# Four graph-attention layers: two units of a layer side by side, and a layer's last unit in three

## The chip, the cores and the metric

The kernel runs on one core of a Trainium2 chip. A core has TensorE (PE in the profile; PEld is its loading of weights), VectorE (DVE), ScalarE (ACT), GpSimd (POOL) and SyncE (SP), which all run their own list of instructions in order and wait for each other by semaphores; SP's queue and POOL's queue issue the transfers. The metric is the time of one execution in microseconds (us), the median of several.

## The reference: what is computed

There are 8192 nodes with 128 features and an adjacency matrix of 8192 x 8192 zeros and ones, of which few are ones; the first rows hold by far the most. Four graph-attention layers run one after the other, each on the whole result of the one before:

```
h = relu(layernorm(x)) @ W                  # per node
s_src, s_dst = h @ a_src, h @ a_dst         # per node (4 heads in the last layer)
e[i,j] = leaky_relu(s_src[i] + s_dst[j])    # where adj[i,j] is 1
x[i] += f(softmax_j(e[i,:]) @ h)
```

f is nothing in layers 0 and 1. In layer 2 attention below a threshold of the row's sum is dropped, the rest is scaled by the number of neighbours, h is added, and ELU is applied; layer 3 has four heads of 32 features and ELU.

## The kernel before

**First part, once.** The adjacency matrix is loaded and turned into lists of edges (up to 866.74 us in the profile). The change leaves it as it is.

**The layers.** The edges of 128 nodes (a tile) are held in chunks of 128 edges; there are 333 chunks. `UNITS` joins tiles to units of work: unit 0 is the hub (tile 0, 34 chunks), units 1 to 7 are one tile each (15, 12, 10, 9, 8, 8 and 7 chunks), 8 to 15 two tiles (14, 12, 12, then 10 chunks), 16 to 25 four tiles (16 chunks five times, 14, then 12 four times). Four tiles are a quad, and `QUAD_DONE` says after which unit a quad's nodes are all done. For each unit of a layer:

- POOL gathers the rows of the edges' targets from `tables[l]` in DRAM, one indirect transfer per chunk (L969), into a ring of 79 chunks (70 in layer 3, whose rows are longer). It waits with `s_summed_piece` until the unit that holds the place has been summed. In layers 0 to 2 the first unit that needs the hub's places is unit 4; in layer 3 it is unit 3.
- SP streams two matrices of each chunk, `turned` and `owners`, two units ahead (`stream_owners`, L809 and L812). The owners' ring holds 48 chunks, and those of unit 1 lie where the hub's were, so SP waits for the hub's weighing (`s_weighted`) before it loads them, and unit 1's `place` on PE waits for them.
- DVE `by_place` (L1629, L1637 in layer 3) spreads the targets' scores; PE `place` (L1093, L1098) sorts them by node; DVE `row_shift` (L1675 to L1690) finds each node's largest; PE `spread` (L1110) brings it back to the edges; DVE `edge_scores` (L1701 to L1709) and ACT `edge_exponent` (L1370) make the weights.
- In layer 2 alone `drop_small`: DVE splits the weights in three (L1718 to L1725), PE `sum_weights` (L1121) sums them, DVE works out the least weight that stays (L1728 to L1744), PE `spread_least` (L1132) brings it to the edges, DVE drops what is below (L1746, L1748).
- DVE `weigh` (L1757) multiplies the gathered rows by the weights; PE `sum_rows` (L1149) sums them by node, two matmul instructions of a chunk, from a float32 copy of `turned` that ACT makes (`widen`, L1344).
- DVE `combine_rows` (L1777, L1780, L1770) adds the sums to x; in layers 2 and 3 ACT `elu_parts` and DVE `elu_rows` (L1788, L1791) follow.
- When a quad is done, its nodes are made ready for the next layer: `node_stats`, `node_rstd`, `node_normal`, `node_transpose` (L608), `node_relu`, `node_product` (L627), `node_copy` (L644), `node_split` (L670 to L679), and SP saves the quad's 512 rows to the next table (`save_table`, L769).

Each engine's list is written out by hand as a loop over u, a turn per unit, with one unit's steps from `by_place` to `sum_rows` all in one turn; `combine_rows` of a unit stands in the next turn, behind the new unit's `by_place`. The first gather of a layer waits for all of the table, with the mean row (`table<-hbar_row`) last. DVE and PE therefore hand one unit to and fro:

```
DVE: by_place(u), combine_rows(u-1), row_shift(u), elu_rows(u-1), edge_scores(u), drop_small(u), weigh(u)
PE:  place(u), spread(u), sum_weights(u), spread_least(u), sum_rows(u)
```

## Time and profile before

| | |
|---|---|
| median of 3 runs | 2804.38 us (2799.55 to 2808.15) |
| the profiled execution | 2809.29 us, its span 2807.5 us |
| edge lists, before the first gather | 866.74 us |
| layer 0, first gather to the next layer's first | 452.54 us |
| layer 1 | 466.26 us |
| layer 2 | 578.16 us |
| layer 3, to the end of the span | 443.80 us |
| busy of the span: DVE, POOL, PE, ACT | 61%, 60%, 50%, 34% |

The span is the profiler's time from the first to the last instruction. A layer's time runs from its first gather to that of the next, since POOL's first gather of a layer waits for the whole table. No engine is busy most of the time: the shares are averages, and which engine a stage waits for has to be read stage by stage.

### The profile page before, as it was taken

What the parts mean: (1) busy time and instruction counts of PE and PEld (TensorE: products, weight loads), DVE (VectorE), ACT (ScalarE), POOL (GpSimd) and SP (SyncE); (2) the same over time, 40 slices, a digit from 0 to 9 for tenths busy, and PEclk for the clock granted to TensorE, in tenths of its full rate; (3) what the DMA queues carried; (4) which work ended last, traced back from release to release, by engine and by line L of the source; (5) the groups of instructions that cost most, each with busy time, mean ns of one, the idle gap of its engine ahead of it and who ended that gap; (6) DMA issues with size and microseconds to landing.
All of it is one profiled execution on the core that took longest, in us unless ns stands there. A gap on an engine that the chain in (4) does not pass through costs nothing.

```text
span 2807.5 us, 59587 instructions
## 1 busy us (share of the span) xinstructions
PE 1412.9 (50%) x23450; PEld 1305.7 (47%) x23450; DVE 1724.0 (61%) x5414; ACT 967.0 (34%) x2028; POOL 1698.4 (60%) x2121
## 2 busy tenths in 40 slices
PE   0266454544442655554455555255555544666554
PEld 0266444444431545454355554254455544555554
DVE  6979999999992454453244545235545453576555
ACT  6467778888871112121011122011111221012121
POOL 1276555555546777773777775477747502777774
PEclk9999999999999866665666567566656665677766
DMA  8679999999983444442434443243433312444442
GB/s 295 234 307 376 363 377 406 397 383 399 407 330 91 107 122 129 113 113 80 103 98 104 133 101 88 81 108 94 105 87 96 92 37 72 101 119 123 142 115 72
DMA packets 166509, 498.34 MB, mean 178 GB/s; under 512 B 32424, under 2 KB 100256, under 8 KB 148816
## 3 DMA queue, kind: packets, MB, share of 16 engines
q1 hardware_dynamic: 119024, 404.83, 39.3%
q0 software_dynamic: 47200, 89.64, 14.6%
q8 instruction: 187, 3.06, 0.4%
q14 instruction: 98, 0.80, 0.1%
HBM read 450.01 MB, written 44.34 MB: 176 GB/s over the span
## 4 chain that ended last, share of the span: by engine, by line
DVE 28%; PE 28%; POOL 18%; issue 15%; ACT 5%; DMA 5%; SPq 1%; DVEq 0%; ACTq 0%; POOLq 0%
POOL arena L969 15%; PE AG L1149 14%; DVE arena L1553 9%; DVE arena L1757 5%; ACT arena L1269 3%; DMA owner_dram<-arena 3%; PE AG L1014 3%; PE D L1098 2%; DVE z L598 2%; PE D L1110 2%; DMA arena<-in_adj 1%; DVE stats L575 1%; PE PT L1014 1%; POOL arena L917 1%; POOL arena L937 1%
## 5 line engine op out<-in xcount | busy, mean ns | idle before, releaser
L969 POOL DMA_INDIRECT arena<-table,columns x1332 | 1259.3, 945 | 662.8 <-issue 411.0
L1149 PE MATMUL AG<-arena 128*128 128x129 f32 (+2 forms) x2664 | 535.5, 388 | 238.3 <-DVE arena L1757 238.0
L1553 DVE FIND_INDEX8 arena<-ones,arena 128x8 uint32<-128x136 bf16 (+15 forms) x592 | 637.6, 1080 | 0.0
L1149 PEld LDWEIGHTS AG<-arena 128*128 128x128 f32 x2664 | 512.3, 297 | 256.8 <-DVE arena L1757 256.8
L1269 ACT ACTIVATE arena<-arena 128x896 bf16<-128x896 int32 (+17 forms) x656 | 511.8, 863 | 60.2 <-DMA arena<-in_adj 42.8
L937 POOL TENSOR_SCALAR arena<-iota_row,arena 128x128 bf16<-128x128 f32 x333 | 196.1, 607 | 160.9 <-DMA owner_dram<-arena 158.7
L1014 PE MATMUL AG<-arena 128*128 128x3 bf16 x5960 | 172.1, 167 | 80.6 <-issue 46.7
L1014 PEld LDWEIGHTS AG<-arena 128*128 128x128 bf16 x5960 | 167.2, 105 | 92.5 <-issue 48.3
L1757 DVE TENSOR_TENSOR arena<-arena,PT 128x1536 f32<-128x1536 f32 (+6 forms) x104 | 193.5, 1861 | 21.2 <-ACT arena L1370 20.3
L917 POOL TENSOR_SCALAR arena<-arena,first 128x544 bf16<-128x544 f32 (+9 forms) x63 | 119.9, 1903 | 131.9 <-ACT first L1282 131.4
L1110 PE MATMUL D<-hs,arena 128*128 128x2 bf16 (+1 forms) x3996 | 121.2, 166 | 152.7 <-DVE hs L1690 152.7
L1110 PEld LDWEIGHTS D<-hs,arena 128*128 128x128 bf16 x3996 | 112.4, 102 | 165.4 <-DVE hs L1690 165.4
L1344 ACT ACTIVATE arena<-arena 128x1536 f32<-128x1536 bf16 (+5 forms) x112 | 163.6, 1464 | 53.7 <-PE AG L1149 53.7
L608 PE MATMUL ZT<-ident,z 128*128 128x128 f32 x256 | 71.1, 433 | 174.6 <-DVE z L598 127.8
L1369 ACT ACTIVATE PT<-arena 128x12 f32<-128x12 f32 (+13 forms) x78 | 15.2, 195 | 403.3 <-DVE arena L1709 402.8
L644 ACT ACTIVATE hs<-HN 128x260 f32<-128x260 f32 (+1 forms) x64 | 25.2, 393 | 364.3 <-PE ZT L627 364.3
L1093 PE MATMUL D<-slot_mask,ident_b 128*128 128x16 bf16 (+3 forms) x252 | 47.2, 187 | 204.9 <-issue 204.8
L670 DVE CAST hs<-hs 128x8 bf16<-128x8 f32 (+1 forms) x64 | 12.9, 202 | 213.6 <-ACT hs L644 211.9
L1654 DVE CUSTOM_DVE_ANT_0 arena<-D,arena 128x512 f32<-128x512 f32 (+1 forms) x63 | 41.4, 662 | 159.3 <-PE D L1084 147.1
L1098 PE MATMUL D<-arena 128*128 128x16 bf16 (+3 forms) x3588 | 137.0, 188 | 0.0
L1084 PE MATMUL D<-ident,arena 128*128 128x128 f32 x238 | 59.0, 409 | 147.4 <-DMA arena<-table,columns 108.4
L1359 ACT ACTIVATE arena<-arena 128x512 f32<-128x512 f32 (+2 forms) x52 | 24.2, 465 | 316.0 <-DVE arena L1770 193.3
(165 smaller groups left out, 2387.2 us busy)
## 6 DMA issues: line engine op xcount, KB each, us to landing
arena<-in_adj SPq DMA_DIRECT2D x128, 2048.0 KB, 11.1
arena<-table,columns POOLq DMA_INDIRECT x1332, 2.6
table<-hs SPq DMA_DIRECT2D x48, 270.0 KB
arena<-turned_dram SPq DMA_DIRECT2D x28, 384.0 KB
arena<-owner_dram SPq DMA_DIRECT2D x28, 384.0 KB
arena<-turned_dram SPq DMA_DIRECT2D x20, 512.0 KB
arena<-owner_dram SPq DMA_DIRECT2D x20, 512.0 KB
arena<-turned_dram SPq DMA_DIRECT2D x24, 320.0 KB
```

Of the source, the lines that this page charges most:

```text
L608: op = nc.tensor.transpose(ZT[:, i * P:(i + 1) * P], z[:, i, :], ident[:, :])
L917: pool.tensor_scalar(onehot[:, piece.item % 2, 0:wide], slot_numbers[:, HUB_SHIFT - SHIFT:HUB_SHIFT - SHIFT + wide], first[:, piece.item:p ...
L937: op = pool.tensor_scalar(turned_st[:, b % 2, c * P:(c + 1) * P], iota_row[:, :], listed_of(PIECES[j])[:, blk.chunk - PIECES[j].at + c, 2: ...
L969: pool.indirect_dma_start(out=rows[0:n, c, :], out_offset=None, in_=tables[l], in_offset=bass.IndirectOffsetOnAxis(ap=columns[0:n, unit.ch ...
L1014: op = nc.tensor.matmul(region[:, c, :], mark[:, at:at + P], of[:, k, :], start=k == 0, stop=k == n - 1)
L1098: op = nc.tensor.matmul(into, turned_chunk(l, unit, c), keyed[:, at:at + nh * K], start=False, stop=c == last and j == 2)
L1110: op = nc.tensor.matmul(into[:, c * 2 * nh:(c + 1) * 2 * nh], owner_chunk(l, unit, c), hs_parts[:, t, at:at + 2 * nh], start=j == 0, stop= ...
L1149: op = nc.tensor.matmul(AG[:, 256 * (t % 4):256 * (t % 4) + wide], turned32[n % 2][:, (c - cs[0]) * P:(c - cs[0] + 1) * P], rows[:, c, 0:w ...
L1269: op = nc.scalar.activation(into[:, at:at + wide], held[:, lo:lo + wide], ACT.Sign)
L1344: nc.scalar.activation(turned32[n % 2][:, 0:len(cs) * P], turned[:, at:at + len(cs) * P], ACT.Copy)\
L1553: op = nc.vector.max_index(where[:, i % 2, r, :], ones[:, 0:8], flags[i % 2][:, places[r]:places[r] + bounds[r + 1] - bounds[r] + 8])
L1757: nc.vector.tensor_tensor(by_head, by_head, weights, ALU.mult).then_inc(s_weighted, 1)
```

## The change

In every turn the engines now work on two units. Turn u has the new unit's `by_place`, `place`, `row_shift`, `spread` and `edge_scores`, and between them the weighing and the sums of unit u - 1; what uses the sums (`combine_rows`, ELU, a quad's nodes) is of unit u - 2, so a layer has NU + 2 turns and not NU + 1. `sum_rows` comes in three parts (a quarter, a half and a quarter of the chunks; the hub's three pieces) that PE does between the new unit's steps. `node_add` and `node_split` stand at the end of a turn. `drop_small` falls into three: `split_weights` and `least_weights` stay with the new unit, and the dropping itself comes in the next turn, ahead of `weigh`. The last unit of four tiles becomes three units, of tiles 60 and 61, 62, and 63 (6, 3 and 3 chunks). SP saves a quad's table rows and the results of a unit a turn or two later. No operation is left out, and the order of the gathers on POOL is the same.

```diff
-GROUPING = [[t] for t in range(8)] + [[t, t + 1] for t in range(8, 24, 2)] + [list(range(t, t + 4)) for t in range(24, 64, 4)]
+GROUPING = [[t] for t in range(8)] + [[t, t + 1] for t in range(8, 24, 2)] + [list(range(t, t + 4)) for t in range(24, 60, 4)] + [[60, 61], [62], [63]]
...
+SUM_PARTS = [TURN_PIECES[unit.u] if unit.hub else
+             [range(0, unit.chunks // 4), range(unit.chunks // 4, 3 * unit.chunks // 4), range(3 * unit.chunks // 4, unit.chunks)]
+             for unit in UNITS]
...
# SP
-                        elif unit.u - 1 in QUAD_DONE:
-                            save_table(l + 1, QUAD_DONE[unit.u - 1])
+                        elif unit.u - 3 in QUAD_DONE:
+                            save_table(l + 1, QUAD_DONE[unit.u - 3])
...
# PE
-                    for u in range(NU + 1):
-                        quad = QUAD_DONE.get(u - 1) if l < 3 else None
+                    for u in range(NU + 2):
+                        quad = QUAD_DONE.get(u - 2) if l < 3 else None
+                        summed = UNITS[u - 1] if 0 < u <= NU else None
                         if u < NU:
                             place(l, UNITS[u])
+                        if summed:
+                            sum_rows(l, summed, 0)
+                        if u < NU:
                             spread(l, UNITS[u])
+                        if summed:
+                            sum_rows(l, summed, 1)
+                        if u < NU and l == 2:
+                            sum_weights(l, UNITS[u])
                         if quad is not None:
                             node_transpose(pe, l + 1, quad)
-                        if u < NU:
-                            if l == 2:
-                                sum_weights(l, UNITS[u])
-                                spread_least(l, UNITS[u])
-                            sum_rows(l, UNITS[u])
+                        if summed:
+                            sum_rows(l, summed, 2)
+                        if u < NU and l == 2:
+                            spread_least(l, UNITS[u])
                         if quad is not None:
                             node_product(pe, l + 1, quad)
...
# DVE
-                        if late is not None:
-                            node_add(dve, l + 1, late)
-                            node_split(dve, l + 1, late)
                         if u == 0:
                             hub_biggest(l)
                         elif u < NU:
                             by_place(l, UNITS[u])
-                        if u:
-                            combine_rows(l, UNITS[u - 1])
+                        if u >= 2:
+                            combine_rows(l, UNITS[u - 2])
+                        if 0 < u <= NU:
+                            if l == 2:
+                                drop_small(l, UNITS[u - 1])
+                            weigh(l, UNITS[u - 1])
                         if u < NU:
                             row_shift(l, UNITS[u])
...
                         if u < NU:
                             edge_scores(l, UNITS[u])
+                            if l == 2:
+                                split_weights(l, UNITS[u])
                         if quad is not None:
                             node_normal(nc.vector, l + 1, quad)
-                        if u < NU:
-                            if l == 2:
-                                drop_small(l, UNITS[u])
-                            weigh(l, UNITS[u])
+                        if late is not None:
+                            node_add(dve, l + 1, late)
+                            node_split(dve, l + 1, late)
+                        if u < NU and l == 2:
+                            least_weights(l, UNITS[u])
```

**PE, layer 2, one turn.** Before, unit 18 (16 chunks): the last of the places (L1093, L1098), the spread (L1110), the transposes of a quad (L608), the sums of weights (L1121), the spread of the least (L1132), the sum of the rows (L1149) and the quad's product (L627).

```order
L1098 MATMUL D<-arena 128x16 x12
L1110 MATMUL D<-hs,arena 128x2 x48
L608 MATMUL ZT<-ident,z 128x128 x4
L1121 MATMUL D<-arena 128x2 x48
L1132 MATMUL D<-arena 128x1 x48
L1149 MATMUL AG<-arena 128x128 x16
L627 MATMUL HN<-wext,z_t 128x136 x2
```

The same place of a turn of the changed kernel; its line numbers stand some lines further (L1157 is `sum_rows`, L1116 the spread, L1127 and L1138 the two of the weights), and L1157 is of the unit before.

```order
L1104 MATMUL D<-arena 128x16 x12
L1157 MATMUL AG<-arena 128x128 x4
L1116 MATMUL D<-hs,arena 128x2 x48
L1157 MATMUL AG<-arena 128x128 x8
L1127 MATMUL D<-arena 128x2 x48
L611 MATMUL ZT<-ident,z 128x128 x4
L1157 MATMUL AG<-arena 128x128 x4
L1138 MATMUL D<-arena 128x1 x48
L630 MATMUL HN<-wext,z_t 128x136 x2
```

The 16 chunks of sums that stood in one piece at the end of the turn now stand in three pieces of 4, 8 and 4, each in front of a step that PE used to wait for.

**DVE, layer 2, the seam of two turns.** Before: the last of the least weights (L1744), the dropping (L1746, L1748), the weighing (L1757), the node's split (L636 to L679; L670 stands for three more), and only then the next unit's `by_place` (L1629).

```order
L1744 TENSOR_TENSOR arena<-arena 128x4
L1746 TENSOR_TENSOR arena<-arena,D 128x16
L1748 TENSOR_TENSOR PT<-arena 128x16
L1757 TENSOR_TENSOR arena<-arena,PT 128x16x128
L636 TENSOR_TENSOR z_total<-z_total,z_sum 128x1
L670 CAST hs<-hs 128x4x8
...
L1629 TENSOR_TENSOR arena<-PT,arena 128x768
L1780 SCALAR_TENSOR_TENSOR arena<-AG,arena,hs 128x128 x4
L1675 TENSOR_REDUCE arena<-D 128x4
```

The changed kernel at the same seam (L1763 is the last of the least weights, L1645 `by_place`, L1805 `combine_rows`, L1782 `weigh`, L1691 the start of `row_shift`):

```order
L1763 TENSOR_TENSOR arena<-arena 128x4
L1645 TENSOR_TENSOR arena<-PT,arena 128x768
L1805 SCALAR_TENSOR_TENSOR arena<-AG,arena,hs 128x128 x4
L1771 TENSOR_TENSOR arena<-arena,D 128x16
L1773 TENSOR_TENSOR PT<-arena 128x16
L1782 TENSOR_TENSOR arena<-arena,PT 128x16x128
L1691 TENSOR_REDUCE arena<-D 128x4
```

`by_place` of the new unit and `combine_rows` of the unit two back now stand between the least weights and the dropping, and the weighing stands ahead of `row_shift`.

**PE, layer 3, the hub and unit 1.** Before: the hub's spread (L1110 x102), the hub's sums (34 chunks), then unit 1's places (128 columns for four heads).

```order
L1110 MATMUL D<-hs,arena 128x8 x102
L1149 MATMUL AG<-arena 128x132 x34
L1093 MATMUL D<-slot_mask,ident_b 128x128
L1098 MATMUL D<-arena 128x128 x45
L1110 MATMUL D<-hs,arena 128x8 x45
```

The changed kernel:

```order
L1116 MATMUL D<-hs,arena 128x8 x102
L1099 MATMUL D<-slot_mask,ident_b 128x128
L1104 MATMUL D<-arena 128x128 x45
L1157 MATMUL AG<-arena 128x132 x12
L1116 MATMUL D<-hs,arena 128x8 x45
L1157 MATMUL AG<-arena 128x132 x22
```

The hub's sums moved behind unit 1's places, and 22 of their 34 chunks behind unit 1's spread too. On DVE the hub's weighing likewise moved behind unit 1's `by_place`.

## Rows read from the trace of the kernel before

**Rows 1.** Busy time by engine in each layer (stretch, length, engines, granted clock, DMA).

```profile
core 0: us, PE busy (x) PEld busy (x) DVE busy (x) ACT busy (x) POOL busy (x), PEclk, DMA share, GB/s
866.74:1319.28 452.54, 234.97 (x2853) 216.21 (x2853) 195.57 (x720) 83.15 (x179) 314.09 (x334) 0.71 0.42 113
1319.28:1785.54 466.26, 236.64 (x2853) 218.28 (x2853) 212.45 (x768) 76.45 (x176) 313.62 (x333) 0.64 0.40 104
1785.54:2363.70 578.16, 292.36 (x4851) 275.00 (x4851) 266.92 (x1136) 104.65 (x228) 315.01 (x333) 0.62 0.33 85
2363.70:2807.50 443.80, 249.16 (x2761) 231.97 (x2761) 257.61 (x563) 76.10 (x156) 316.53 (x333) 0.67 0.42 109
```

**Rows 2.** POOL in order of time, each layer's first gather: start, length, [idle before].

```profile
866.74 1.20 POOL L969 DMA_INDIRECT arena<-table,columns  x1 [7.35 <-issue]
...
1319.28 0.96 POOL L969 DMA_INDIRECT arena<-table,columns  x1 [37.24 <-DMA table<-hbar_row]
...
1785.54 0.96 POOL L969 DMA_INDIRECT arena<-table,columns  x1 [51.41 <-DMA table<-pad_row]
1786.81 0.95 POOL L969 DMA_INDIRECT arena<-table,columns  x1 [0.31 <-issue]
...
2363.70 0.96 POOL L969 DMA_INDIRECT arena<-table,columns  x1 [127.66 <-DMA table<-hbar_row]
...
2780.53 0.91 POOL L969 DMA_INDIRECT arena<-table,columns  x1 [0.30 <-issue]
```

**Rows 3.** POOL's waits in layer 2: for what, us in total, times, longest.

```profile
POOL arena L969 <- PE AG L1149: 35.2, 3, 15.3
```

**Rows 4.** Timeline, layer 2, one turn of 16 chunks with a quad, selected.

```profile
2183.11 0.95 DVE L1629 TENSOR_TENSOR arena<-PT,arena 128x768 bf16<-128x768 f32 x1
2187.09 1.44 PE L1110 MATMUL D<-hs,arena 128*128 128x2 bf16 x48 [1.43 <-DVE hs L1690]
2192.51 1.47 PE L1121 MATMUL D<-arena 128*128 128x2 bf16 x48
2194.92 1.44 PE L1132 MATMUL D<-arena 128*128 128x1 bf16 x48 [0.94 <-DVE arena L1741]
2196.83 2.29 DVE L1757 TENSOR_TENSOR arena<-arena,PT 128x2048 f32<-128x2048 f32 x1
2199.18 6.74 PE L1149 MATMUL AG<-arena 128*128 128x128 f32 x32 [2.82 <-DVE arena L1757]
2206.94 0.40 ACT L644 ACTIVATE hs<-HN 128x272 f32<-128x272 f32 x1 [13.50 <-PE ZT L627]
```

**Rows 5.** Busy time in that turn, and in two turns of 10 chunks.

```profile
2183.11:2208.70 25.59, 14.42 (x240) 13.80 (x240) 12.41 (x52) 5.45 (x12) 15.19 (x17) 0.60 0.37 91
2024.99:2061.00 36.01, 19.06 (x296) 18.07 (x296) 17.92 (x82) 6.72 (x17) 16.71 (x19) 0.62 0.31 80
```

**Rows 6.** Timeline, layer 3, the hub's weighing to unit 1's spread.

```profile
2418.56 4.69 DVE L1757 TENSOR_TENSOR arena<-arena,PT 128x4352 f32<-128x4352 f32 x1 [0.60 <-ACT arena L1370]
2423.31 9.78 PE L1149 MATMUL AG<-arena 128*128 128x132 f32 x68 [6.61 <-DVE arena L1757]
...
2431.96 6.29 DVE L1637 TENSOR_TENSOR arena<-PT,arena 128x1920 bf16<-128x1920 f32 x3 [8.71 <-DMA arena<-table,columns]
...
2438.41 5.01 PE L1098 MATMUL D<-arena 128*128 128x128 bf16 x45
...
2440.19 0.95 POOL L969 DMA_INDIRECT arena<-table,columns  x1 [0.30 <-issue]
...
2444.87 1.36 PE L1110 MATMUL D<-hs,arena 128*128 128x8 bf16 x45 [1.46 <-DVE hs L1690]
```

**Rows 7.** DMA issues: KB each, us from issue to landing.

```profile
arena<-in_adj SPq DMA_DIRECT2D x128, 2048.0 KB, 11.1
...
arena<-in_adj SPq DMA_DIRECT2D x1, 256.0 KB, 2.8
```

**Rows 8.** Timeline, layer 0: the hub's sums, and unit 4's first gather.

```profile
923.66 10.27 PE L1149 MATMUL AG<-arena 128*128 128x129 f32 x68 [6.16 <-DVE arena L1757]
...
955.78 0.94 POOL L969 DMA_INDIRECT arena<-table,columns  x1 [0.30 <-issue]
```

**Rows 9.** Timeline, ends of layers: layer 0's last `combine_rows`; the last store.

```profile
1305.06 1.13 DVE L1777 SCALAR_TENSOR_TENSOR xs<-AG,arena,xs 128x128 f32<-128x128 f32 x4
...
2803.80 0.38 SPq L817 DMA_DIRECT2D out_x<-xs  x1
```

More of the change, by code:

```diff
@@ L840, in _ @@
                     else:
-                        save_x(UNITS[-1])
+                        for unit in UNITS[-3:]:
+                            save_x(unit)
                 sp.wait_ge(s_out, 16 * NU)
@@ L1134, in spread_least, with sum_rows @@
                 op.then_inc(s_least_spread, 1)
[L1136 removed]
+            def sum_rows(l, unit, part):
                 g, wide = l * NU + unit.u, F if l == 2 else F + HEADS[l]
[L1138 to L1151 removed]
+                rows, cs = rows_of(l, unit), SUM_PARTS[unit.u][part]
+                n = turn_piece(l, unit.u, part if unit.hub else 0)
+                first = cs[0] if unit.hub else 0
+                if part == 0:
+                    pe.wait_ge(s_weighted, g + 1)
+                    if due(banks_before(unit)):
+                        pe.wait_ge(s_sums_read, l * NU + banks_before(unit))
+                if part == 0 or unit.hub:
+                    pe.wait_ge(s_turned32, n + 1)
+                for i, t in enumerate(unit.tiles):
+                    mine = unit.chunks_of(i)
+                    for c in cs:
+                        if c in mine:
+                            op = nc.tensor.matmul(AG[:, 256 * (t % 4):256 * (t % 4) + wide],
+                                                  turned32[n % 2][:, (c - first) * P:(c - first + 1) * P],
+                                                  rows[:, c, 0:wide], start=c == mine[0], stop=c == mine[-1])
+                if part == 2 or unit.hub:
                     op.then_inc(s_summed_piece, 1)
@@ L1427, in _ @@
                 for l in range(LAYERS):
-                    for u in range(NU + 1):
-                        quad = QUAD_DONE.get(u - 1) if l < 3 else None
+                    for u in range(NU + 2):
+                        quad = QUAD_DONE.get(u - 2) if l < 3 else None
                         if u < NU:
@@ L1709, in edge_scores, with split_weights @@
                 nc.vector.tensor_scalar(e, e, 0.0, None, ALU.min).then_inc(s_edge, 1)
-            def drop_small(l, unit):
-                u, C, nt = unit.u, unit.chunks, len(unit.tiles)
+            def split_weights(l, unit):
+                u, C = unit.u, unit.chunks
                 g = l * NU + u
-                bank = D[g % 2]
                 w = rows_of(l, unit)[:, :, F]
-                sums = bank[:, 384:384 + 2 * nt].rearrange("p (t g) -> p t g", g=2)
                 dve.wait_ge(s_edge_exp, g + 1)
@@ L1726, in drop_small, with least_weights @@
                                         ALU.subtract).then_inc(s_weight_parts, 1)
+            def least_weights(l, unit):
+                u, nt = unit.u, len(unit.tiles)
+                g = l * NU + u
+                sums = D[g % 2][:, 384:384 + 2 * nt].rearrange("p (t g) -> p t g", g=2)
                 dve.wait_ge(s_sums, u + 1)
@@ L1916, in _ @@
                 for l in range(LAYERS):
-                    for u in range(NU + 1):
-                        quad = QUAD_DONE.get(u - 1) if l < 3 else None
-                        late = QUAD_DONE.get(u - 2) if l < 3 else None
-                        if late is not None:
-                            node_add(dve, l + 1, late)
-                            node_split(dve, l + 1, late)
+                    for u in range(NU + 2):
+                        quad = QUAD_DONE.get(u - 2) if l < 3 else None
+                        late = QUAD_DONE.get(u - 3) if l < 3 else None
                         if u == 0:
```

43 lines of the change are left out of this document (18 added, 25 removed).

## The prediction

> **What bounds the kernel now.** I read first the busy time by layer [rows 1], then POOL's timeline at each layer's start [rows 2], since a layer begins with a gather that waits for all of the last one. POOL does 333 gathers in a layer, about 0.95 us each with 0.3 us between two, 1.25 us apart [rows 2]. The first gather of layer 0 starts at 866.74, and the last ends at 1319.28 - 37.24 = 1282.04: 415.3 us. In the same way layer 1 takes 414.9 (1319.28 to 1785.54 - 51.41) and layer 3 417.7 (2363.70 to 2780.53 + 0.91). Layer 2 takes 450.5 (1785.54 to 2236.04), of which 35.2 are three waits until old units have been summed [rows 3], so 415.3 as well without them. Three layers are thus gathers without a hole, and what follows the last gather is a tail: 37.2, 51.4, 127.7 and 26.1 us (the last: 2807.5 - 2781.44). The reader is to see that a layer is 415 us of gathers plus a tail, and that no change to DVE's or PE's order can take more than the tails and the 35.2.
>
> The tail of layer 2 is long since its units fall behind the gathers. A turn of 16 chunks takes 25.6 us (2183.11 to 2208.70), where its gathers take 16 x 1.25 = 20.0. DVE is busy for 12.4 of it and PE for 14.4 [rows 5]: the two work by turns. While PE sums for 6.7 us DVE waits, and the product, ACT's copy and the split still come before the next `by_place`; while DVE finds and drops the least weights PE waits 0.94 and 2.82 [rows 4]. Two turns of 10 chunks take 36.0 for 25.0 of gathers, with DVE busy for 17.9 and PE for 19.1 [rows 5].
>
> **The change, part by part.** Added or removed work is next to nothing: the same matmuls and elementwise work, two more units a layer (some 20 small DVE instructions each). Moved: the sums beside the next unit.
>
> *Length of a turn in layer 2.* DVE becomes the chain. Its busy 12.4 stays; of the waits there remain the spread of the least (1.44 and a hand-over, say 1.7) with nothing but `by_place` and `combine_rows` beside it, and hand-overs to PE and ACT around the spread and the exponent, say 1.5 together. That gives 12.4 + 1.7 + 1.5 = 15.6, or 14 if `by_place` covers the first. PE's own 14.4 lies beside it; if no wait of one fell beside the other it would be some 18. All are under 20.0: the turn now waits for its gathers. For two turns of 10 chunks the same sum gives 17.9 + 2 x 2.5 = 23 against 25.0, a close fit. If it is 10% off, a few us of lag gather over units 5 to 15 and are made up in units 16 to 20, with 4 to 5 us to spare in each; a ring of 79 chunks holds such a lag without a stop of POOL. So the 35.2 go and layer 2's gathers take 415.3.
>
> *The weights on TensorE.* The granted clock in layer 2 averages 0.62 [rows 1], between the levels 1.2 and 2.4 GHz, so more than half of the time is at the lower, and the turn with 6.74 us of sums had 0.60 [rows 5]. Smaller bursts with waits between them can only bring the sums to the lower level throughout. The Trainium skill (TensorE: Matmul & The Clock Gate, HAM oscillation — how this bites in real kernels) says that idle gaps between bursts drop the clock and that bursts should be kept together, which speaks against cutting the sums in three. Going by it the 6.74 us would be nearer 7.5 and PE's 14.4 nearer 16, still below 20.0; by the rows the sum is the same. What it would change is the small units' close fit, which the range carries.
>
> *The hub.* Here the new order costs. The hub's weighing stood right behind its exponent and now stands behind unit 1's `by_place`, which waits for unit 1's gathers. And PE sums the hub only after `place(1)`, which waits for owners that SP may load only once the hub is weighed. In layer 3 [rows 6]: unit 1's gathers are issued by 2440.19 less 12 x 1.25 for unit 2, about 2425; with 2 us to land `by_place(1)` starts at 2427 (it was 2431.96 with the owners' transfers in its way) and takes 6.29, so the weighing starts at 2433.3, 14.7 later than 2418.56. Then come the owners, 480 KB: 256 KB landed in 2.8 us and 2048 KB in 11.1 [rows 7], so 3.8 in proportion. Then 5.0 for the places and 1.4 for the spread, all ahead of the end of the sums. The sums' end goes from 2433.1 by 14.7 + 3.8 + 5.0 + 1.4 = 24.9 to 2458. Unit 3's gathers need the hub's places of the ring and would start at 2440.2: **POOL stops for 18 us**, and since from there on every turn of layer 3 is shorter than its gathers, all 18 arrive at the end. The bounds are 10 (gathers landing later hide nothing, but faster owners and sums at the higher clock save 8) and 25. In layer 0 the same step costs: `by_place(1)` ready at about 930, 1.7 long, so the weighing starts 12.7 later; 3.8 for owners, 1.3 and 1.3 for places and spread, which have 32 columns and not 128. 933.9 + 19 = 953, and unit 4's gathers, the first that need the place, start at 955.78 [rows 8]: hidden by 3 us. Layer 1 is alike. In layer 2 the hub was weighed late anyway (after its own least weights), but the sums of unit 1's weights now stand ahead of the hub's last piece: I take a stop of 1.5, 0 to 6.
>
> *The tails.* In layer 0 unit 25's `by_place` came 6 us after its gathers had landed; it now comes at once, but a unit passes through two more turns. With G the end of the last gather: the three last units' gathers land 5.6 before, 1.9 before and 1.9 after G. The turn of unit 25 still weighs 12 chunks, shifts, does a quad's nodes and a late split: 9 us, from G - 5.6 to G + 3.5. Unit 26's turn has the same quad work and 6 chunks: 9, to 12.7. Unit 27's: 5, to 17.8. Then weighing and summing 3 chunks, 2, to 20, `combine_rows` and the last quad. From there the steps are those of before: 1305.06 to 1319.28 is 14.2 [rows 9], less 0.8 for one tile in place of four: 13.4. Tail 20 + 13.4 = **33.5** in place of 37.2. Layer 1 has a split that is 1.2 longer at each of four places: **38.5** in place of 51.4. Layer 2's turns each add the dropping, ELU, the split of weights and the least weights: 13.4, 12.4, 9 and 3 us in place of 9, 9, 5 and 2, and its first starts at G + 0.7, since the turn before it takes 13.8: 0.7 + 13.4 + 12.4 + 9 + 3 + 2 = 40.5, and 13.4 more: **54** in place of 127.7. Layer 3 has no nodes: turns of 8, 6.6 and 5.4 from G - 5.6, then 1.2 weighing, 1.3 sums, 1.8 for the last ELU and 3.7 from the last store's issue to the end (2803.80 to 2807.5 [rows 9]): **22** in place of 26.1.
>
> **The sum.** Layer 0: 415.3 + 33.5 = 448.8 (452.5 before). Layer 1: 414.9 + 38.5 = 453.4 (466.3). Layer 2: 415.3 + 1.5 + 54 = 470.8 (578.2). Layer 3: 417.7 + 18 + 22 = 457.7 (443.8). Together 1830.7 in place of 1940.8: **110 less**, of which layer 2 gives 107, layers 0 and 1 16.6, and layer 3 takes 14 back. The profiled execution's 2809.3 becomes 2699; the median of before lies 4.9 lower, so 2694; I say 2695.
>
> **Rivals.**
> - *Layer 2 stays behind its gathers* (chance 15%). If its turn of 16 chunks is 18 to 21, since PE in order makes `spread` wait for a piece of sums and the next step on DVE waits for `spread`, and that of 10 chunks 14, the lag is 11 x 1.5 for the small units and nothing to 10 for the large ones. For it speaks the close fit of the small units and PE's 14.4 of busy time; against it that each piece is a quarter, 1.7 us. Layer 2 is then 20 to 45 longer, 2720 to 2740.
> - *The hub's stop in every layer* (7%). If the owners take 8 us and not 3.8, or the gathers of unit 1 land late, layers 0 to 2 stop by up to 5 to 10 each as well: 2710 to 2725. Against it: 3 us of room in layer 0 only.
> - *POOL's gathers grow longer beside a busier DVE* (3%). In layer 3 DVE was busy for 58% and a gather took 417.7/333 = 1.254, in layer 0 43% and 1.247 [rows 1, 2]; so layer 2, at 57%, would pay 2 or 3 us. The Trainium skill (SBUF — State Buffer, SBUF: two separate sides) says that VectorE and GpSimd share one port pair, that one of them blocks fully while the other holds it, and that such a transfer can take several times as long; by the rows it does not come to that here. Were it to double one gather in ten, a layer would pay 42 and the whole 2850.
> - *Slower than before* (4%). One mechanism: DVE's list in layer 2 waits for PE's list and PE's for DVE's so that the two units still run one after the other (a turn of 25 or more), and the two longer hand-overs and the hub's stop come on top: layer 2 at 578 or more, layer 3 at 458, layers 0 and 1 16.6 better: 2809. It decides where layer 2's turns of 16 chunks average above 25; at 22 the kernel is faster by about 40.
> - *As forecast* (71%), its own range 2675 to 2715.
>
> **How the numbers follow.** The predicted time is that of the likeliest case. Upward the range takes in rivals one and two: 2745. Downward it takes in the bounds of the tails (layer 2 at 45 and not 54), the hub's 10 and not 18, and 5 each in layers 0 and 1: 2665. A change of 0.3% (8 us) is about what a measurement of this kernel can tell from none. Faster by more: 0.94; within: 0.02; slower: 0.04.
>
> **What would show it.** In the changed kernel's trace: POOL's waits for sums in layer 2 shrink from 35.2 to below 6, and one wait of 10 to 25 appears before unit 3's first gather in layer 3; none in layers 0 and 1. POOL's wait before layer 3's first gather falls from 127.7 to about 54, that before layer 2's from 51.4 to about 38, that before layer 1's from 37.2 to about 33. In layer 2 `by_place` of units 16 to 20 waits for gathers and their turns are 20 apart. If instead DVE waits for PE there, the first rival holds. The prediction is wrong if layer 2 takes over 500, or if any of layers 0, 1 and 3 stops POOL at more than the one place.

## The result, and the profile after

The changed kernel takes **2709.26 us** (median of 4 runs, 2707.0 to 2713.33) against 2806.22 us for the kernel before on the same chip: a ratio of 0.9659, 95% interval 0.9645 to 0.9672, 3.4% faster. The prediction said 2695 with a range of 2665 to 2745. The profiled execution is the run of 2707.0; its span is 2705.1.

Busy time of the changed kernel by layer, and of one turn of 16 chunks in layer 2 (stretch, length, PE, PEld, DVE, ACT, POOL, granted clock, DMA share, GB/s), to be laid beside [rows 1, 5]; x is the number of instructions:

```profile
863.59:1315.58 451.99, 230.54 (x2853) 213.96 (x2853) 195.52 (x748) 85.05 (x185) 313.07 (x333) 0.73 0.43 113
1315.58:1770.46 454.88, 236.59 (x2853) 219.79 (x2853) 212.17 (x796) 78.37 (x182) 312.85 (x334) 0.62 0.42 107
1770.46:2247.85 477.39, 310.72 (x4851) 289.27 (x4851) 273.62 (x1196) 105.40 (x238) 315.40 (x334) 0.56 0.40 103
2247.85:2705.10 457.25, 237.84 (x2761) 216.89 (x2761) 258.81 (x601) 80.25 (x168) 314.82 (x333) 0.69 0.41 106
2076.22:2096.04 19.82, 15.69 (x246) 15.12 (x243) 12.28 (x51) 5.57 (x12) 15.24 (x16) 0.50 0.43 118
```

Layer 2 went from 578.16 to 477.39 and layer 1 from 466.26 to 454.88; layer 0 hardly moved (452.54, 451.99) and layer 3 got longer (443.80, 457.25). DVE's busy time in layer 2 is 273.6 in place of 266.9: no work went away, it only lies closer together. (A layer's tail is, as in the prediction, the time from the end of its last gather to the first gather of the next layer, or to the end of the span.) The turn of 16 chunks has the same 12.3 of DVE and passes in 19.8 in place of 25.6.

POOL's timeline, each layer's first gather and the two places where it stopped (start, length, [idle before]), against [rows 2, 3]:

```profile
863.59 1.19 POOL L975 DMA_INDIRECT arena<-table,columns  x1 [7.35 <-issue]
...
1315.58 0.95 POOL L975 DMA_INDIRECT arena<-table,columns  x1 [37.74 <-DMA table<-hbar_row]
...
1770.46 0.95 POOL L975 DMA_INDIRECT arena<-table,columns  x1 [40.86 <-DMA table<-pad_row]
...
1862.25 0.94 POOL L975 DMA_INDIRECT arena<-table,columns  x1 [3.49 <-PE AG L1157]
...
2247.85 0.96 POOL L975 DMA_INDIRECT arena<-table,columns  x1 [57.59 <-DMA table<-hbar_row]
...
2340.49 0.94 POOL L975 DMA_INDIRECT arena<-table,columns  x1 [16.69 <-PE AG L1157]
...
2679.31 0.90 POOL L975 DMA_INDIRECT arena<-table,columns  x1 [0.30 <-issue]
```

The tail before layer 3 is 57.6 and was 127.7. The 35.2 of stops in layer 2 are one of 3.5, before unit 4; a new one of 16.7 stands in layer 3, before unit 3.

The longest chain, share of the span by engine, first of the kernel before, then of the changed one:

```profile
DVE 28%; PE 28%; POOL 18%; issue 15%; ACT 5%; DMA 5%; SPq 1%; DVEq 0%; ACTq 0%; POOLq 0%
```

```profile
POOL 44%; DVE 18%; issue 17%; PE 9%; DMA 6%; ACT 5%; SPq 1%; DVEq 0%; ACTq 0%; POOLq 0%
```

PE's share fell from 28% to 9% and POOL's rose to 44%: where the chain ran through sums it now runs through gathers. The turn itself, layer 2 of the changed kernel, selected rows from one weighing to the next (before: [rows 4]):

```profile
2073.88 0.96 DVE L1645 TENSOR_TENSOR arena<-PT,arena 128x768 bf16<-128x768 f32 x1 [6.53 <-DMA arena<-table,columns]
2076.22 2.29 DVE L1782 TENSOR_TENSOR arena<-arena,PT 128x2048 f32<-128x2048 f32 x1
2078.56 2.08 PE L1157 MATMUL AG<-arena 128*128 128x128 f32 x8 [2.09 <-DVE arena L1782]
2080.43 1.47 PE L1116 MATMUL D<-hs,arena 128*128 128x2 bf16 x48
2081.76 3.76 PE L1157 MATMUL AG<-arena 128*128 128x128 f32 x16
2085.31 1.47 PE L1127 MATMUL D<-arena 128*128 128x2 bf16 x48
2087.52 1.91 PE L1157 MATMUL AG<-arena 128*128 128x128 f32 x8
2089.23 1.47 PE L1138 MATMUL D<-arena 128*128 128x1 bf16 x48
2096.04 2.29 DVE L1782 TENSOR_TENSOR arena<-arena,PT 128x2048 f32<-128x2048 f32 x1
```

PE's three steps for the new unit stand between the pieces of the old unit's sums without a wait noted before them, and the wait that is left is DVE's `by_place`, 6.53 for a gather. Over the layer that wait is the largest of DVE's (us in total, times, longest):

```profile
DVE arena L1645 <- DMA arena<-table,columns: 65.3, 13, 10.5
```

### The profile page after: what moved, and what is told of

Read it like the earlier page. It is cut to its first block, busy times and chain, and to the rows that moved or that the text cites. A ratio compares the mean times of both kernels' runs of the same rounds, so it can differ in the third digit from the quotient of the medians.

```text
span 2705.1 us, 59845 instructions
## 1 busy us (share of the span) xinstructions
PE 1417.3 (52%) x23450; PEld 1306.8 (48%) x23450; DVE 1733.5 (64%) x5568; ACT 974.3 (36%) x2062; POOL 1693.5 (63%) x2121
## 3 DMA queue, kind: packets, MB, share of 16 engines
q1 hardware_dynamic: 121360, 404.83, 40.9%
## 4 chain that ended last, share of the span: by engine, by line
POOL 44%; DVE 18%; issue 17%; PE 9%; DMA 6%; ACT 5%; SPq 1%; DVEq 0%; ACTq 0%; POOLq 0%
POOL arena L975 41%; DVE arena L1569 11%; ACT arena L1285 3%; PE AG L1020 2%; PE AG L1157 2%; DMA owner_dram<-arena 2%; DMA arena<-in_adj 1%; PE PT L1020 1%; POOL arena L923 1%; DVE arena L1782 1%; DMA arena<-table,columns 1%; POOL arena L943 1%; DVE stats L578 1%; PE HN L630 1%; DVE arena L1543 1%
## 5 line engine op out<-in xcount | busy, mean ns | idle before, releaser
L1157 PE MATMUL AG<-arena 128*128 128x129 f32 (+2 forms) x2664 | 556.6, 380 | 99.4 <-DVE arena L1782 98.4
L1157 PEld LDWEIGHTS AG<-arena 128*128 128x128 f32 x2664 | 498.6, 281 | 109.5 <-DVE arena L1782 109.3
L1285 ACT ACTIVATE arena<-arena 128x896 bf16<-128x896 int32 (+17 forms) x656 | 511.8, 863 | 55.9 <-DMA arena<-in_adj 37.7
L1645 DVE TENSOR_TENSOR arena<-PT,arena 128x768 bf16<-128x768 f32 (+10 forms) x81 | 75.0, 926 | 351.5 <-DMA arena<-table,columns 351.5
L1099 PEld LDWEIGHTS D<-slot_mask,ident_b 128*128 128x128 bf16 x252 | 27.4, 109 | 500.6 <-issue 414.2
L1360 ACT ACTIVATE arena<-arena 128x1536 f32<-128x1536 bf16 (+6 forms) x120 | 166.0, 1387 | 247.0 <-PE AG L1157 247.0
L1782 DVE TENSOR_TENSOR arena<-arena,PT 128x1536 f32<-128x1536 f32 (+7 forms) x112 | 194.0, 1732 | 1.0
L1653 DVE TENSOR_TENSOR arena<-PT,arena 128x1024 bf16<-128x1024 f32 (+10 forms) x81 | 90.9, 1178 | 120.2 <-DMA arena<-table,columns 120.1
L1385 ACT ACTIVATE PT<-arena 128x12 f32<-128x12 f32 (+14 forms) x84 | 16.2, 193 | 405.5 <-DVE arena L1725 398.8
L591 ACT ACTIVATE logv<-mv,eps 128x4 f32<-128x4 f32 x64 | 19.0, 297 | 358.7 <-DVE mv L583 358.7
L1116 PEld LDWEIGHTS D<-hs,arena 128*128 128x128 bf16 x3996 | 119.4, 103 | 53.5 <-DVE hs L1706 44.7
L1116 PE MATMUL D<-hs,arena 128*128 128x2 bf16 (+1 forms) x3996 | 123.4, 166 | 34.6 <-DVE hs L1706 34.1
L1104 PEld LDWEIGHTS D<-arena 128*128 128x128 bf16 x3588 | 139.5, 108 | 1.2
```

Source lines behind the costliest of these rows:

```text
L1104: op = nc.tensor.matmul(into, turned_chunk(l, unit, c), keyed[:, at:at + nh * K], start=False, stop=c == last and j == 2)
L1116: op = nc.tensor.matmul(into[:, c * 2 * nh:(c + 1) * 2 * nh], owner_chunk(l, unit, c), hs_parts[:, t, at:at + 2 * nh], start=j == 0, stop= ...
L1157: op = nc.tensor.matmul(AG[:, 256 * (t % 4):256 * (t % 4) + wide], turned32[n % 2][:, (c - first) * P:(c - first + 1) * P], rows[:, c, 0:w ...
L1285: op = nc.scalar.activation(into[:, at:at + wide], held[:, lo:lo + wide], ACT.Sign)
L1360: nc.scalar.activation(turned32[n % 2][:, 0:len(cs) * P], turned[:, at:at + len(cs) * P], ACT.Copy)\
L1653: op = nc.vector.tensor_tensor(keyed[:, j * C * nh * K:(j + 1) * C * nh * K].rearrange("p (c h k) -> p c h k", h=nh, k=K), place.unsqueeze ...
```

## Experiments

Theory A is the prediction's: a layer is 415 of gathers, plus stops, plus the tail; layer 2 gained since two units overlap, the new order of the hub costs a stop in layer 3, and pieces and split are as costed. The rivals B differ by run and are named in the expectations. The kernel before took 2803.35, 2803.46, 2811.06 and 2803.19 us beside the four sets of runs; layers are compared within the profiles.

**The last unit alone.** Two kernels take the split and the overlap apart: the changed kernel with the last unit whole, and the kernel before with it in three.

```diff
# whole_last, of the changed kernel; split_only is the reverse edit of the kernel before
-GROUPING = [[t] for t in range(8)] + [[t, t + 1] for t in range(8, 24, 2)] + [list(range(t, t + 4)) for t in range(24, 60, 4)] + [[60, 61], [62], [63]]
+GROUPING = [[t] for t in range(8)] + [[t, t + 1] for t in range(8, 24, 2)] + [list(range(t, t + 4)) for t in range(24, 64, 4)]
```

> The changed kernel with the last four tiles in one unit of 12 chunks again; the two units side by side stay. Theory A (each of the small last units costs a whole turn of fixed work, and in layer 2 a turn is 10 to 15 us): layer 0 within 2, layer 1 within 2, layer 2 shorter by about 13 (its tail 57.6 becomes 44), layer 3 longer by 2 to 4, together 6 to 12 us faster than the changed kernel, about 2700. Theory B (the split is what shortens the tails, since only 3 chunks are weighed and summed at the end): each tail 4 us longer or more, 16 us slower, about 2725.

> The kernel before with the last unit in three and nothing else. Theory A (in a serial turn three small units are three full hand-to-hand chains): by_place to combine_rows of the last quad grows from 15 to about 29 us in layers 0 and 1, by 20 in layer 2, by 8 in layer 3, together 50 to 60 slower than before, about 2860. Theory B (less to weigh and sum at the end, the rest hidden): within 5 us of before or faster.

whole_last: **2695.49** (ratio to the kernel before 0.961, 95% interval 0.9594 to 0.9626; in the same form below). split_only: **2834.68** (1.0104, 1.0087 to 1.0121). POOL's timeline of whole_last, the starts of layers 1, 2 and 3:

```profile
1313.45 0.95 POOL L975 DMA_INDIRECT arena<-table,columns  x1 [34.99 <-DMA table<-hbar_row]
...
1763.49 0.95 POOL L975 DMA_INDIRECT arena<-table,columns  x1 [35.91 <-DMA table<-pad_row]
...
2231.93 0.96 POOL L975 DMA_INDIRECT arena<-table,columns  x1 [48.65 <-DMA table<-hbar_row]
```

The split costs 2.8, 5.0 and 8.9 in the tails of layers 0 to 2 and gives back 2.0 in layer 3's (24.9 against 26.9): 14.6 net, and the two kernels' medians differ by 13.8. A had the sign and the reason, but expected less (6 to 12, and nearly all of it in layer 2). It costs in the old order too, 31.3 by the medians, with tails of 46.2, 57.5, 139.6 and 29.7 in place of 37.2, 51.4, 127.7 and 26.1: worse than B had it, but only some half of A's 50 to 60. A turn has a fixed part, as the `by_place` of units 25 to 27 show, in layer 2 of the changed kernel:

```profile
2193.00 0.45 DVE L1645 TENSOR_TENSOR arena<-PT,arena 128x288 bf16<-128x288 f32 x1
...
2207.04 0.30 DVE L1645 TENSOR_TENSOR arena<-PT,arena 128x144 bf16<-128x144 f32 x1
...
2220.43 0.30 DVE L1645 TENSOR_TENSOR arena<-PT,arena 128x144 bf16<-128x144 f32 x1
```

The turn of unit 25 still weighs 12 chunks and takes 14.0; that of unit 26 weighs 6 and takes 13.4. Two turns more cost more than smaller last ones save. The overlap alone is thus worth 107.9 (2803.35 to 2695.49), more than the whole change with its 97.0, and the split takes 13.8 of it back. Which of the steps moved for the overlap (the sums beside the next unit, `combine_rows` two turns later, `node_split` at a turn's end) gives how much was not taken apart further.

**The hub.** hub_first weighs the hub ahead of unit 1's `by_place` and sums all of it ahead of unit 1's `place`:

```diff
# PE
+                        if u == 1:
+                            for part in range(3):
+                                sum_rows(l, summed, part)
+                            summed = None
                         if u < NU:
                             place(l, UNITS[u])
# DVE
+                        if u == 1:
+                            if l == 2:
+                                drop_small(l, UNITS[0])
+                            weigh(l, UNITS[0])
                         if u == 0:
                             hub_biggest(l)
...
-                        if 0 < u <= NU:
+                        if 1 < u <= NU:
```

> The changed kernel, but in turn 1 the hub is weighed ahead of unit 1's by_place, and PE sums the hub ahead of unit 1's places. Theory A (the stop of POOL is the hub's weighing and sums standing behind unit 1): no wait of POOL before unit 3's gathers in layer 3 (16.7 in the changed kernel) and none before unit 4's in layer 2 (3.5), so 20 us faster than the changed kernel, about 2689. Theory B (the stop comes from the transfers or from the four heads' longer by_place, whatever the order): the stop stays at 10 or more, within 5 us of the changed kernel.

**2686.85** (0.9583, 0.9567 to 0.9599). Layer 3 took 439.63 in place of 457.25 and layer 2 472.62 in place of 477.39, and in both POOL never stopped for sums for more than 0.3 (layers 2 and 3: for what, us, times, longest):

```profile
POOL arena L975 <- PE AG L1157: 0.3, 1, 0.3
```

Two more kernels take the chain of the stop apart. hub_weigh_first has the DVE half of this edit alone, so that PE still sums behind unit 1's places. owners_49 leaves the order of the changed kernel and gives the owners' ring one place more, 49 = 34 + 15, so that those of unit 1 no longer wait for the hub's weighing:

```diff
# owners_49
-O_ROOM, T_ROOM = 48, 66
+O_ROOM, T_ROOM = 49, 66
```

> The changed kernel with only DVE's half of the hub edit: the hub weighed ahead of unit 1's by_place, PE's order left as in the changed kernel. Theory A (each link of the hub's chain costs what its row shows; PE still needs unit 1's by_place, 6.3 us behind the gathers, before the places and the sums): the stop of POOL in layer 3 falls from 16.7 to 9 to 12, and the kernel is 5 to 8 us faster than the changed one. Theory B (the weighing's place is all of it): the stop is gone, 17 to 20 us faster.

> The changed kernel with 49 chunks in the owners' ring and not 48, so that unit 1's owners lie beside the hub's and need not wait until the hub is weighed. Theory A (the places of unit 1 waited for that load, 3.8 us, and then stood 5.0 us ahead of the hub's sums; now they lie beside the weighing): the stop in layer 3 falls from 16.7 to about 8, and the kernel is 8 to 12 us faster than the changed one. Theory B (the load is no link): the stop stays at 15 or more.

hub_weigh_first: **2706.93** (0.964, 0.9624 to 0.9655). owners_49: **2703.51** (0.9622, 0.9607 to 0.9636). Unit 3's first gather in layer 3, of the one and of the other:

```profile
2338.25 0.95 POOL L975 DMA_INDIRECT arena<-table,columns  x1 [9.56 <-PE AG L1157]
```

```profile
2344.27 0.95 POOL L975 DMA_INDIRECT arena<-table,columns  x1 [8.77 <-PE AG L1157]
```

Each takes 7 to 8 of the 16.7 away, and neither all: the late weighing and the owners with the places behind them are two links of one chain, as costed. In both the stop of 3.5 in layer 2 is gone too. What this is worth in the total is less clear. Their medians are 2.3 and 5.8 below the changed kernel's, where 5 to 8 and 8 to 12 were expected; by the ratios it is 5 and 10, since the kernel before took longer beside these two, and the intervals of hub_weigh_first and of the changed kernel overlap. In their profiles the first part took 868.3 and 871.9 in place of 863.6, and layer 3 went from 457.3 to 451.2 and 450.5, a little less than the shorter stops would give. The stops show the links; the totals can't price each.

**The sums in one piece.** Between `place` and `spread`, as a block, except the hub's:

```diff
# PE
                         if summed:
-                            sum_rows(l, summed, 0)
+                            for part in range(1 if summed.hub else 3):
+                                sum_rows(l, summed, part)
...
-                        if summed:
+                        if summed and summed.hub:
                             sum_rows(l, summed, 1)
```

> The changed kernel with the sums of every unit but the hub in one piece, between the new unit's places and its spread. Theory A (cutting in three hides the sums behind DVE's steps; the gathers hide most of what is lost): turns of 16 chunks in layer 2 still wait for gathers, small ones lag, tails of layers 0 to 2 longer by 3 to 8 each, together 5 to 20 us slower than the changed kernel, 2714 to 2730. Theory B (the bursts cost clock, and one piece gets it back): granted clock higher than 0.66 over the layers and the kernel as fast or faster.

**2721.99** (0.9708, 0.9692 to 0.9724), 12.7 slower than the changed kernel. Layers 1 and 2:

```profile
1320.31:1782.68 462.37, 238.34 (x2853) 221.74 (x2853) 211.01 (x796) 77.17 (x182) 312.89 (x333) 0.62 0.39 105
1782.68:2258.40 475.72, 294.94 (x4851) 276.87 (x4851) 271.91 (x1196) 104.38 (x238) 315.75 (x333) 0.63 0.38 104
```

The granted clock in layer 2 is 0.63 in place of 0.56, and PE is busy 16 us less; over the four layers it is 0.67 in place of 0.65, so that B's 0.66 was just passed, but its faster kernel did not come. The turns of layer 2 are longer in this order: from unit 2 to unit 16 no `by_place` waits for a gather, and the lag is made up only from unit 17 on:

```profile
2065.48 0.96 DVE L1646 TENSOR_TENSOR arena<-PT,arena 128x768 bf16<-128x768 f32 x1 [1.74 <-DMA arena<-table,columns]
```

POOL did not stop for that lag, its gathers without the stop of 3.3 took 416.7 as in pieces (416.3), and the tail is even shorter, 55.7 in place of 57.6, at a granted clock of 0.59 in place of 0.50. So in layer 2 the pieces are worth nothing and may cost some 2 us; what of it is the clock and what the order, this run, which changes both, can't say. The total came out as A had it, but not where A had it: A expected 3 to 8 in each tail of layers 0 to 2, and they are 1.6 and 7.4 longer and 1.9 shorter, layer 3's 2.9 longer; 2.9 of the profiles' 15.1 lies in the first part, which no edit touches. In layer 1 the turn of unit 25 began 0.9 behind the end of the last gather and not 2.2 ahead of it, and took 13.2 in place of 9.7, with its 12 chunks of sums in one stretch of 5.35 and a granted clock of 0.63 in place of 0.82.

**How long is a turn without its gathers?** In layer 2 all units but the hub gather every second chunk only and weigh old rows for the others (so the results are not those of the reference), once in the changed kernel, once in the kernel before.

```diff
+def gathers(l, unit):
+    return [c for c in range(unit.chunks) if l != 2 or unit.hub or c % 2 == 0]
...
-                        for c in range(unit.chunks):
+                        for c in gathers(l, unit):
```

> The changed kernel with every second gather of layer 2 left out (all units but the hub), so that what layer 2 takes is its turns and not POOL. Theory A (a turn of 16 chunks is 15 to 16 us on its own, two of 10 chunks 23): units 16 to 20 run at 15 to 16.5 us a turn, and layer 2 takes about 436 in place of 477. Theory B (the two lists wait for each other, 18 to 21 a turn, and the gathers of 20 only just hide it): layer 2 at 460 or more.

> The kernel before with every second gather of layer 2 left out in the same way. Theory A (layer 2 was bound by its serial turns and not by POOL): turns of 16 chunks stay at 24 to 25.6 us and layer 2 within 5 of 578. Theory B (POOL's gathers were part of it): layer 2 shorter by 20 or more.

half_gathers: **2656.56** (one run), half_gathers_before: **2807.82** (one run). DVE's weighings of four units of 16 chunks in the changed kernel so cut, and one of its turns:

```profile
2042.41 2.29 DVE L1786 TENSOR_TENSOR arena<-arena,PT 128x2048 f32<-128x2048 f32 x1
...
2057.96 2.29 DVE L1786 TENSOR_TENSOR arena<-arena,PT 128x2048 f32<-128x2048 f32 x1
...
2072.94 2.29 DVE L1786 TENSOR_TENSOR arena<-arena,PT 128x2048 f32<-128x2048 f32 x1
...
2088.58 2.29 DVE L1786 TENSOR_TENSOR arena<-arena,PT 128x2048 f32<-128x2048 f32 x1
```

```profile
2058.00:2073.00 15.00, 14.10 (x236) 13.88 (x235) 12.39 (x52) 5.46 (x11) 8.62 (x10) 0.53 0.54 154
```

From weighing to weighing a turn takes 15.0 to 15.6, and two turns of 10 chunks take 22.4 (1967.11 to 1989.51, by `by_place`). In the three turns shown PE is busy for 43.3 of 46.2 us and DVE for 36.9: the two overlap nearly whole, and PE is the fuller one. In the turn shown the longest chain stays on PE from the first piece of sums to beyond the next weighing (its first and last step there):

```profile
2060.30 2.08 PE AG L1161 x8
...
2073.55 0.92 PE ZT L634 x4
```

In the turns on either side it runs mostly over ACT and DVE.

Layer 2 fell to 423.7 (436 was expected). The kernel before gained nothing from the same cut: its layer 2 took 577.84, with turns of 24.1 to 24.4 from weighing to weighing. So before, the engines by turns bound layer 2, and now gathers do, up to the last gather.

**Both repairs, and a shorter drain.** hub_first_whole is hub_first with the last unit whole. drain adds to it that unit NU - 1, the last, is combined a turn earlier, and PE and ACT are reordered to match; of that the cut shows DVE's part:

```diff
# DVE, of hub_first_whole
-                        if u >= 2:
+                        if 2 <= u <= NU:
                             combine_rows(l, UNITS[u - 2])
...
+                        if u == NU and l >= 2:
+                            combine_rows(l, UNITS[u - 1])
...
+                        if u == NU:
+                            if l >= 2:
+                                elu_rows(l, UNITS[u - 1])
+                            else:
+                                combine_rows(l, UNITS[u - 1])
+                            if l < 3:
+                                node_stats(dve, l + 1, QUAD_DONE[u - 1], x_ready(l, u - 1))
```

> The changed kernel with both edits: the hub weighed and summed ahead of unit 1, and the last four tiles in one unit. Theory A (the two costs are apart, one a stop of POOL, one in the tails): the gains add, 22 for the hub and 14 for the tails, about 2673. Theory B (they overlap): no better than 2683.

> The changed kernel with the hub first and the last unit whole, as in hub_first_whole, and a shorter end of a layer: in turn NU PE ends the last unit's sums ahead of the quad's transposes, and the last unit's combine_rows, ELU and statistics come in that turn and not in the next. Theory A (the tails are a chain of DVE and ACT steps in their written order): 1 us less in layers 0 and 1, 4 in layer 2, together 6 less than hub_first_whole, about 2671. Theory B (the last steps are bound elsewhere): no change.

> hub_first_whole once more, on the same chip as drain_2, so that the two can be compared. Ratio to the kernel before 0.953 to 0.956, as the first time.

> drain once more beside hub_first_whole_2. Theory A (its earlier end of a layer is worth 6 us, and the first pair of runs hid it since they ran on two chips): 4 to 8 us below hub_first_whole_2, tails of layer 2 about 4 shorter. Theory B (what it takes from one step it gives back in another): the tails of layers 0 and 1 the same or longer, layer 2 shorter by 2, the two kernels within 2 us.

hub_first_whole: **2677.45** (0.9542, 0.9523 to 0.9562) and again **2674.57** (0.9543, 0.953 to 0.9556). drain: **2685.12** (0.9561, 0.9547 to 0.9576) and **2678.19** (0.9558, 0.9542 to 0.9573). The two repairs add up (2709 - 14 - 22 = 2673 from the medians). The last two runs are the same two kernels once more, side by side. The drain gave nothing, and A was wrong on it both times: there its median was 3.6 us slower, and each of its five times lies above all five of hub_first_whole_2, though the two ratios' intervals overlap. B had the direction, but not the sizes: the tails of layers 0 and 1 are 3.0 and 1.9 longer, that of layer 2 is 0.1 shorter and not 2, and the two kernels are 3.6 apart and not within 2. In layer 0 of drain_2 the tail is 36.24 and hub_first_whole_2's 33.27:

```profile
1302.50 0.13 DVE L639 TENSOR_TENSOR z_total<-z_total,z_sum 128x1 f32<-128x1 f32 x1
1302.74 0.60 ACT L620 ACTIVATE z_t<-ZT 128x512 f32<-128x512 f32 x1 [4.10 <-DVE z_total L639]
```

ACT's `node_relu` (L620) of the quad before is held for 4.10 by `node_add` (L639), which stands last in DVE's turn, now behind the steps that were brought forward; in hub_first_whole_2 the same step had waited for 1.90, and for PE. The last `combine_rows` came 18.5 after the end of the last gather in place of 19.7, but from it to the next layer 17.7 passed in place of 13.6. hub_first_whole is the fastest kernel measured with nothing left out: 4.6% faster than before, 1.2% faster than the change.

## Why the prediction was right

**The view of a layer held.** Gathers, stops and tails of the changed kernel against the prediction:

| | gathers | stops | tail | layer | predicted |
|---|---|---|---|---|---|
| layer 0 | 414.3 | 0 | 37.7 | 452.0 | 415.3 + 33.5 = 448.8 |
| layer 1 | 414.0 | 0 | 40.9 | 454.9 | 414.9 + 38.5 = 453.4 |
| layer 2 | 416.3 | 3.5 | 57.6 | 477.4 | 415.3 + 1.5 + 54 = 470.8 |
| layer 3 | 415.7 | 16.7 | 24.9 | 457.3 | 417.7 + 18 + 22 = 457.7 |

The four layers come to 1841.5 in place of 1830.7. Of the 10.8 the tails are 13.1, the stops 0.7, and the gathers take 3.0 back. The profiled executions came out 102.3 apart (2809.29 and 2707.0): 99.3 of it in the layers and some 3 in the first part, which the change leaves alone; the medians are 97.0 apart. The 2709.26 lies 14.3 above the forecast. (The lower end of the range adds up to 2668 from the terms named, not to 2665; it does not matter here.)

**The turn of layer 2.** Predicted 15.6 and hidden under 20.0 of gathers; measured 15.0 to 15.6 with the gathers cut, and 19.8 with them; two turns of 10 chunks, predicted 23, took 22.4 with the gathers cut. The first rival, a layer 2 that stays behind, did not come: `by_place` waits for gathers there, 20 apart, as the prediction had it. The length is right, but not for the reason given, and in that there is luck: the prediction added it up on DVE (12.4 busy and 3.2 of waits) and laid PE's 14.4 beside it. With the gathers cut PE is busy for 14.1 to 14.7 of each turn and DVE for 12.2 to 12.4, so PE is at least as much of the chain as DVE. The 20.0 of gathers hid that.

The small units did not fall further behind. `by_place` of units 5, 8 and 9 in layer 2:

```profile
1893.79 0.95 DVE L1645 TENSOR_TENSOR arena<-PT,arena 128x768 bf16<-128x768 f32 x1
...
1922.39 1.55 DVE L1645 TENSOR_TENSOR arena<-PT,arena 128x1344 bf16<-128x1344 f32 x1
...
1936.72 1.36 DVE L1645 TENSOR_TENSOR arena<-PT,arena 128x1152 bf16<-128x1152 f32 x1 [3.94 <-DMA arena<-table,columns]
```

The turns of units 5 to 7 take 28.6 for 23 chunks, whose gathers take 28.7: they hold the lag that the hub left and do not shorten it. It is made up at unit 8, whose 14 chunks take POOL 17.5 while unit 7's turn lasts 8.3, and at unit 9 `by_place` waits for a gather.

**The clock.** Granted 0.56 in layer 2 in place of 0.62, and 0.50, the lower of the two levels (1.2 GHz) throughout, in the turn shown; PE's pieces take 2.08 + 3.76 + 1.91 = 7.75 in place of 6.74, and PE is busy for 15.7 in place of 14.4. The prediction had 7.5 and 16 going by the Trainium skill (TensorE: Matmul & The Clock Gate, HAM oscillation — how this bites in real kernels), and the trace agrees. Up to the last gather it cost no time: the turns of units 16 to 20 wait for gathers by 6 us and more, and POOL's one stop in the layer is the hub's. In the tail of layer 2 nothing hides it: PE had 0.50 there too, and was busy for 33.1 of the 57.6. How much of the tail's 3.6 too many is the clock no run shows by itself.

**The hub.** Predicted a stop of 18 in layer 3, measured 16.7. The chain in the changed kernel, to be laid beside [rows 6]:

```profile
2311.54 6.29 DVE L1653 TENSOR_TENSOR arena<-PT,arena 128x1920 bf16<-128x1920 f32 x3 [8.88 <-DMA arena<-table,columns]
2317.74 4.68 DVE L1782 TENSOR_TENSOR arena<-arena,PT 128x4352 f32<-128x4352 f32 x1
2322.45 0.33 SPq L815 DMA_DIRECT2D arena<-owner_dram  x1
2327.09 0.29 PE L1099 MATMUL D<-slot_mask,ident_b 128*128 128x128 bf16 x1 [25.70 <-DMA arena<-owner_dram]
2327.18 4.11 PE L1104 MATMUL D<-arena 128*128 128x128 bf16 x45
2331.12 2.92 PE L1157 MATMUL AG<-arena 128*128 128x132 f32 x24
2333.88 1.27 PE L1116 MATMUL D<-hs,arena 128*128 128x8 bf16 x45
2335.01 5.20 PE L1157 MATMUL AG<-arena 128*128 128x132 f32 x44
```

Every link is there in the predicted order: the weighing starts 69.9 after the layer's first gather (said 69.6), the owners are issued when it ends, 4.6 to PE's first place (said 3.8), 4.2 for the places (said 5.0), the spread 1.3 (1.4), the sums 8.1 in two pieces. hub_first, hub_weigh_first and owners_49 each break a link. In layers 0 and 1 there was no stop, as said; layer 2's was 3.5 and not 1.5, inside its bounds. Here the mechanism was right and not only the number.

**The mis-sized term is the tails.** Each is 2.4 to 4.2 us longer than costed. In layer 0, with G = 1315.58 - 37.74 = 1277.84, unit 25's turn began at G - 2.8 (said G - 5.6), and the last `combine_rows` stood at G + 24.6 (said G + 20); from there 13.2 to the next layer (said 13.4). In layer 2, G = 2190.26, the last stood at G + 42.4 (said 40.5), and 15.2 followed (said 13.4). A second fault is one of method: the split was costed only as part of the new tail, never against a last unit left whole, so that it loses 14.6 us was not seen.

**POOL's gathers** did not lengthen beside a busier DVE: 414.0 to 416.3 a layer, 1.243 to 1.250 us each, with DVE busy for up to 57% of the layer (273.62 of 477.39). The block by a shared port pair, of which the Trainium skill tells (SBUF — State Buffer, SBUF: two separate sides), does not show in these gathers; that section has it for VectorE instructions of certain kinds only, and whether one of them runs beside a gather here is not shown.

## What to carry to other kernels

Write a stage as the stream that can't be shortened plus the stops in it plus the tail behind it, and cost a reordering of the other engines against those two alone: here one layer gave 100.8 us and the other three could give little. Overlapping two units helps until the stream is the bound, but the first unit and the last ones pay for it: an odd first unit (34 chunks, whose buffers the next units need) should go ahead of the overlap, and a smaller last unit is worth it only while a turn's fixed part is small against its chunks. When two engines overlap, add up the turn on each of them: the fuller one here was PE and not DVE.
Price each part of a change against leaving that part out, not only against the kernel before.

## What the runs showed of the hardware

The granted clock of TensorE in the edge-list part, 100 to 700 us, was 1.00 in the changed kernel and 0.56 in whole_last, with the same program there. First the changed kernel, then whole_last:

```profile
100.00:700.00 600.00, 321.13 (x8427) 295.81 (x8428) 566.36 (x1490) 457.23 (x836) 345.58 (x531) 1.00 0.94 368
```

```profile
100.00:700.00 600.00, 317.48 (x8436) 292.15 (x8437) 565.65 (x1491) 457.12 (x836) 346.08 (x531) 0.56 0.94 368
```

It made no difference: PE was busy for 321 and 317 us, and the first gather came at 863.59 and 864.10. Which of the two an execution gets did not follow from the kernel in the runs here: the four executions of the changed kernel have a mean granted clock of 0.760, 0.764, 0.613 and 0.616 over the whole span, at 2707.0, 2708.8, 2713.3 and 2709.7 us. What decides it is open.
